# The last stage (multi-layer perceptron and layer norm) run inside layer 1's loop, 128 rows a step, at rows read from a table

## The edit

The phase of the last stage is taken out, with the barrier ahead of it. A table `starts` of row numbers is computed once on VectorE, in the first phase, from the groups' first nodes: window k + 1 starts 128 rows behind window k, but not beyond the first node of group k + 1, whose sums are still open. There are 198 windows (196 groups and 2 extra), so windows overlap and rows can be computed and stored more than once. A new helper `walk` drives SyncE, TensorE, ScalarE and VectorE over the groups and reads the row numbers into registers. In its step g TensorE sums group g, transposes window g - 4, makes the first product of window g - 5 and the second of window g - 6; VectorE marks group g, adds group g - 3, forms the hidden input of window g - 5, the leaky ReLU of g - 6 and the statistics of g - 7. The load of x1 for window g - 6 is issued in SyncE's step g. After the groups, steps without groups drain the windows, and a loop `left_over` does blocks of 128 rows that are left, as many as the chip has counted. The stage works on one bank of 128 rows at a time where it worked on pairs of blocks. The weights, biases and the computation per row are the same.

```diff
+def walk(eng, tag, groups, step, back, extra=0, wants=()):
+
+
+
+    loops = (groups - back) // U
+    pool = []
+
+    def part(j, steps, last):
+        held, used = [], 0
+        for table, width, lag, limit in wants:
+            lo, hi = max(steps[0] - lag, 0), min(last - lag, limit)
+            n = max(hi - lo, 0) * width
+            while len(pool) < used + n:
+                pool.append(eng.alloc_register(f"{tag}_{len(pool)}"))
+            regs, used = pool[used:used + n], used + n
+            if n:
+                eng.load(regs, table[0:1, bass.ds(lo * width if j is None else j * (U * width) + lo * width, n)])
+            held.append((lo, width, regs))
+
+        def near(k, g):
+            lo, width, regs = held[k]
+            return regs[(g.c - lo) * width:(g.c - lo + 1) * width]
+
+        for c in steps:
+            step(Group(j, c), near)
+
+    part(None, range(back), back)
+    with eng.Fori(0, loops) as j:
+        part(j, range(back, back + U), back + U)
+    part(None, range(back + U * loops, groups + extra + back), groups + extra + back)
...
+                passed, limits, step_on = (prod[:, :, :].rearrange("p t d -> p (t d)")[0:1, k:k + groups + EXTRA] for k in (0, 256, 512))
+                v.memset(limits, -float(nodes))
+                v.memset(step_on, -float(P))
+                link(v.memset(starts[:, 0:1], 0))
+                link(v.tensor_scalar(limits[:, 0:groups - 1], first_f[:, 1:groups], -1.0, None, ALU.mult))
+                link(v.tensor_tensor_scan(passed, step_on, limits, 0.0, ALU.add, ALU.max))
+                v.tensor_scalar(starts[:, 1:groups + EXTRA], passed[:, 0:groups + EXTRA - 1], -float(nodes - P), -1.0,
+                                ALU.max, ALU.mult)
+                rest = starts[:, groups + EXTRA + 1:groups + EXTRA + 2]
+                link(v.tensor_scalar(rest, passed[:, groups + EXTRA - 1:groups + EXTRA], float(nodes + P - 1), None, ALU.add))
+                link(v.tensor_scalar(rest, rest, 7, None, ALU.arith_shift_right))
+                link(v.tensor_copy(limits[:, 0:1], rest))
+                link(v.tensor_scalar(starts[:, groups + EXTRA:groups + EXTRA + 1], limits[:, 0:1], -float(P), float(nodes),
+                                     ALU.mult, ALU.add))
...
+        across_bank, z_bank, out_bank = ph[0][:, 1, :], ph[0][:, T // 2, :], ph[1][:, T // 2, :]
+        x1_slot = [relu_h[1][:, t, :] for t in range(U)]
+        hT_slot, h_slot = [relu_h[1][:, t, :] for t in (4, 5)], [relu_h[1][:, t, :] for t in (6, 7)]
+        out_slot = [relu_h[0][:, t, :] for t in range(2)]
+        windows = groups + EXTRA
+        left = starts[:, windows:windows + 2]
+
+        def in_range(g, n):
+            return g.j is not None or 0 <= g.c < n
+
+        def left_over(eng, tag, body):
+
+            span = [eng.alloc_register(f"{tag}_start"), eng.alloc_register(f"{tag}_count")]
+            n, n16 = eng.alloc_register(f"{tag}_n"), eng.alloc_register(f"{tag}_n16")
+            eng.load(span, left)
+            eng.reg_mov(n16, 16)
+
+            def one_window():
+                body(span[0], lambda: eng.snap(n, min_val=1, max_val=1 << 20), lambda: eng.snap(n16, min_val=1, max_val=1 << 20))
+                eng.reg_add(span[0], span[0], P)
+                eng.reg_add(n16, n16, 16)
+
+            further_windows(eng, n, span, one_window)
...
+                def rows_of(start):
+                    at = sp.snap(start, min_val=0, max_val=nodes - P)
+                    return bass.AP(x1_table.tensor, at * D, [[D, P], [1, D]])
...
-                with sp.Fori(0, groups // U - 1) as j:
-                    for s in range(U):
-                        load(Group(j, s))
-                for n in range(groups - U, groups):
-                    load(Group(None, n), min(P, -(-(edges - n * G) // T)))
+                def load_window(k, start):
+                    wait_alone(sp, sp_waits, S("x1_used"), k.times(1, 1))
+                    sp.dma_start(x1_slot[k.c % U], rows_of(start)).then_inc(S(f"x1_in{k.c % U}"), 16)
+
+                def step(g, near):
+                    if in_range(g, groups):
+                        load(g, P if g.j is not None else min(P, -(-(edges - g.c * G) // T)))
+                    if in_range(g + -6, windows):
+                        load_window(g + -6, near(0, g + -6)[0])
+
+                walk(sp, "sp1", groups, step, 6, EXTRA, [(starts, 1, 6, windows)])
...
-                    further_windows(pe, n, near(g), further)
+                    further_windows(pe, n, span, further)
                     pe.wait_ge(S("added"), g.times(1, 1))
                     pe.wait_ge(S("edge_made"), g.times(1, 1))
                     visit(banks[s], s, edge_buf[s]).then_inc(S("neigh_summed"), 1)
 
-                sweep(pe, groups, step, spans, 1)
+                def product_down(h, x1):
+                    pe.matmul(out_bank, ident[:, :], x1, start=True, stop=False)
+                    pe.matmul(out_bank, ident[:, :], b2[:, :], start=False, stop=False)
+                    return pe.matmul(out_bank, h, w2[:, :], start=False, stop=True)
+
+                def across(k):
+                    s = k.c % U
+                    pe.wait_ge(S(f"x1_in{s}"), k.use(16, 16))
+                    pe.wait_ge(S("hT_made"), k.times(1, 1))
+                    pe.transpose(across_bank, x1_slot[s], ident[:, :]).then_inc(S("x1_across"), 1)
+
+                def up(k):
+                    pe.wait_ge(S("hT_made"), k.times(1, 2))
+                    pe.wait_ge(S("act_made"), k.times(1, 1))
+                    pe.matmul(z_bank, w1[:, :], hT_slot[k.c % 2], start=True, stop=True).then_inc(S("z_made"), 1)
+
+                def down(k):
+                    pe.wait_ge(S("act_made"), k.times(1, 2))
+                    pe.wait_ge(S("normed"), k.times(1, 1))
+                    product_down(h_slot[k.c % 2], x1_slot[k.c % U]).then_inc(S("x1_used"), 1)
+
+                def step(g, near):
+                    if in_range(g, groups):
+                        sum_group(g, near(0, g))
+                    for stage, lag in ((across, 4), (up, 5), (down, 6)):
+                        if in_range(g + -lag, windows):
+                            stage(g + -lag)
+
+                walk(pe, "pe1", groups, step, 6, EXTRA, [(spans, 2, 0, groups)])
...
+                def out_rows(start):
+                    at = act.snap(start, min_val=0, max_val=nodes - P)
+                    return bass.AP(out.tensor, at * D, [[D, P], [1, D]])
+
+                def bias_to(of, ready):
+                    act.activation(of, z_bank, ACT.Identity, bias=b1[:, 0:1])
+                    act.activation(z_bank, z_bank, ACT.Identity, bias=b1[:, 0:1]).then_inc(S(ready), 1)
+
+                def root(st, ready):
+                    act.activation(st[:, 8:9], st[:, 7:8], ACT.Sqrt, bias=eps[:, 0:1]).then_inc(S(ready), 1)
+
+                def scale(of, st, ready):
+                    act.activation(of, out_bank, ACT.Identity, bias=st[:, 10:11], scale=st[:, 9:10]).then_inc(S(ready), 1)
+
+                def add_b1(k):
+                    act.wait_ge(S("z_made"), k.times(1, 3))
+                    act.wait_ge(S("x1_used"), k.times(1, 3))
+                    bias_to(h_slot[k.c % 2], "z_biased")
+
+                def finish(k, start):
+                    st = stat[k.c % 2][:, 0, :]
+                    act.wait_ge(S("f_var"), k.times(1, 1))
+                    root(st, "f_std")
+                    act.wait_ge(S("rows_out"), k.times(16, 16))
+                    act.wait_ge(S("f_offset"), k.times(1, 1))
+                    scale(out_slot[k.c % 2], st, "normed")
+                    wait_alone(act, act_waits, S("normed"), k.times(1, 2))
+                    wait_alone(act, act_waits, S("rows_out"), k.times(16, 32))
+                    act.dma_start(out_rows(start), out_slot[k.c % 2]).then_inc(S("rows_out"), 16)
+
+                def step(g, near):
+                    if in_range(g, windows):
+                        add_b1(g)
+                    if in_range(g + -1, windows):
+                        finish(g + -1, near(0, g + -1)[0])
+
+                walk(act, "act1", groups, step, 1, EXTRA, [(starts, 1, 1, windows)])
+                wait_alone(act, act_waits, S("rows_out"), 16 * windows + 32)
+                act.sem_inc(S("left_done"), 1)
...
+                def hidden(of, start, ready):
+                    v.scalar_tensor_tensor(of, across_bank, 2.0, nodes_from(start), ALU.mult, ALU.add).then_inc(S(ready), 1)
+
+                def leaky_of(of, ready):
+                    v.scalar_tensor_tensor(of, of, MLP_SLOPE, z_bank, ALU.mult, ALU.max).then_inc(S(ready), 1)
+
+                def h_in(k, start):
+                    wait_alone(v, v_waits, S("x1_across"), k.times(1, 1))
+                    wait_alone(v, v_waits, S("z_made"), k.times(1, 1))
+                    hidden(hT_slot[k.c % 2], start, "hT_made")
+
+                def leaky(k):
```

(120 more changed lines are left out.)

## What the kernel has to compute

```python
def _L1_gnn_ref(node_feat, edge_feat, src, dst, W1, b1, W2, b2):
    m = node_feat[src] + edge_feat
    neigh = jax.ops.segment_sum(m, dst, num_segments=node_feat.shape[0])
    h = 2.0 * node_feat + neigh
    h = h @ W1 + b1
    h = jnp.where(h > 0, h, 0.01 * h)
    return h @ W2 + b2
...
edge_index = jnp.stack([src, dst])
x = _layernorm(x + _L0_gnn_ref(x, edge_index, ...), axis=-1)
x = _layernorm(x + _L1_gnn_ref(x, edge_attr_128, src, dst, L1_gnn_W1, L1_gnn_b1, L1_gnn_W2, L1_gnn_b2), axis=-1)
return x
```

## The kernel as it stood

| what | value |
|---|---|
| time, median of 3 | 4597.95 us (4595.09 to 4600.14) |
| the profiled execution's own time | 4598.67 us |
| its span | 4596.9 us |
| PE busy | 3472.8 us (76%) |
| DVE busy | 2100.1 us (46%) |
| ACT busy | 585.6 us (13%) |
| POOL busy | 3145.5 us (68%) |

### Profiler output for the unedited kernel

One profiled execution on the slowest core, in us unless ns is written; L12 is line 12 of the kernel. 1 busy time (PEld: TensorE's weight loads), 2 busy tenths in 40 slices (PEclk: granted clock), 3 DMA queues, 4 the chain that ended last, 5 costly groups with the idle time before them and its releaser, 6 DMA issues. The chain is left out here.

```text
span 4596.9 us, 71382 instructions
## 1 busy us (share of the span) xinstructions
PE 3472.8 (76%) x18612; PEld 2609.2 (57%) x18613; DVE 2100.1 (46%) x6935; ACT 585.6 (13%) x1637; POOL 3145.5 (68%) x3295
## 2 busy tenths in 40 slices
PE   6899999999999999999686555555555555555559
PEld 4555556556556556556475555555555555555557
DVE  5567666766766766766475111111111111111117
ACT  4111111111111111111053000000000000000005
POOL 1777777777777777777334777777777777777750
PEclk9899999999999999999798777777777777777779
DMA  7544444444444444444345333333333333333323
GB/s 209 155 112 110 115 112 110 113 111 113 115 111 111 114 110 113 114 112 112 90 128 96 108 103 107 103 108 103 108 104 107 106 105 108 103 108 103 106 68 114
DMA packets 460317, 512.32 MB, mean 111 GB/s; under 512 B 179918, under 2 KB 360014, under 8 KB 460278
## 3 DMA queue, kind: packets, MB, share of 16 engines
q1 hardware_dynamic: 289410, 268.46, 20.6%
q0 software_dynamic: 100352, 208.93, 18.1%
q10 hardware_dynamic: 70516, 34.47, 2.6%
HBM read 464.25 MB, written 47.30 MB: 111 GB/s over the span
## 5 line engine op out<-in xcount | busy, mean ns | idle before, releaser
L516 POOL DMA_INDIRECT rows<-xl_table,src_idx x1568 | 1577.6, 1006 | 546.2 <-issue 530.1
L1091 POOL DMA_INDIRECT rows<-x_table,src_idx x1568 | 1480.2, 944 | 504.9 <-issue 477.5
L547 PE MATMUL ph<-node_of,xr_win 128*128 128x512 f32 x784 | 752.8, 1095 | 1.3 <-issue 1.3
L1105 PE MATMUL pA<-edge_of,dst_row 128*128 128x128 f32 x1568 | 330.4, 397 | 463.7 <-DMA rows<-x_table,src_idx 404.8
L1105 PE MATMUL pT<-node_of,dst_row 128*128 128x128 f32 x1568 | 325.6, 393 | 439.4 <-DMA rows<-x_table,src_idx 393.4
L1105 PEld LDWEIGHTS pA<-edge_of,dst_row 128*128 128x128 f32 x1568 | 308.1, 302 | 479.7 <-issue 479.7
L1105 PEld LDWEIGHTS pT<-node_of,dst_row 128*128 128x128 f32 x1568 | 304.0, 298 | 455.2 <-issue 455.2
L584 PE MATMUL pA<-wmsg,edge_of 128*128 128x136 f32 x3168 | 426.2, 289 | 7.1 <-DVE edge_of L801 6.6
L584 PEld LDWEIGHTS pA<-wmsg,edge_of 128*128 128x128 f32 x3168 | 386.0, 193 | 11.3 <-issue 7.9
L573 PE MATMUL pT<-att_heads,relu_h 128*128 128x56 f32 x3136 | 390.8, 278 | 1.3 <-DVE shifted L830 1.3
L659 ACT ACTIVATE relu_h<-ph 128x512 f32<-128x512 f32 x392 | 234.0, 597 | 1187.8 <-PE ph L547 1187.8
(11 more groups left out here) (169 smaller groups left out, 4107.2 us busy)
## 6 DMA issues: line engine op xcount, KB each, us to landing
dst_row<-in_dst SPq DMA_DIRECT2D x196, 513.0 KB
dst_row<-in_edge_attr SPq DMA_DIRECT2D x195, 512.0 KB, 3.6
rows<-xl_table,src_idx POOLq DMA_INDIRECT x1568
rows<-x_table,src_idx POOLq DMA_INDIRECT x1568, 2.5
sums_table<-win ACTq DMA_DIRECT2D x198, 68.0 KB
rows<-in_x SPq DMA_DIRECT2D x100, 128.0 KB, 2.3
xr_win<-xr_table SPq DMA_DIRECT2D x196, 64.0 KB
sums_table<-win ACTq DMA_DIRECT2D x1, 6868.0 KB
```

The lines of the kernel that those rows point to most:

```text
L516: pool.indirect_dma_start(rows[s][:, t, :], None, xl_table[:, :], bass.IndirectOffsetOnAxis(ap=src_idx[s][:, t:t + 1], axis=0))\
L547: return [pe.matmul(h[:, k:k + 4, :], xr_of[:, :], by_tile[:, k:k + 4, :], start=False, stop=stop) for k in range(0, T, 4)]
L1091: pool.indirect_dma_start(rows[s][:, t, 0:D], None, x1_table[:, :], bass.IndirectOffsetOnAxis(ap=src_idx[s][:, t:t + 1], axis=0))\
L1105: ins = pe.matmul(bank, m[:, t, :], one_hot[:, t, :], start=(k == 0 and t == 0), stop=(k == 1 and t == T - 1))
```

## A guess before measuring

GpSimd's gathers, 9.97 us a group, were taken to pace layer 1, hiding the last stage except its drain: 4597.9 - 116.4 + 36 + 5 + 4 + 5 = 4531.5, stated as 4530 us, range 4502 to 4572.

## Measured

New time over old: 0.9827, so faster.

The changed kernel takes 4517.59 us (median of 4, 4515.52 to 4521.29) against 4597.4 us: a ratio of 0.9827, 95% interval 0.981 to 0.9844, or 79.8 us less. The forecast was 4530 us. The profiled execution took 4521.29 us, its span is 4519.5 us.

A forecast was written before the change was run, and what follows sets the result against it.

The forecast's parts named there:

- The drain: After layer 1's sums: eight draining steps of 4.5 us, 36 us, plus about 5 us for the last store and end.
- The allowance of 5 us for the layer: Layer 1's loop: 5 us allowed over the layer, though GpSimd should keep its pace with the added steps.
- the table of starts: At the start, ahead of the first product: ten VectorE operations, most of them linked, cost about 4 us, an estimate.
- the forecast's starting point: Time of the kernel before from which the sum starts: 4597.9 us.
- GpSimd keeps its pace: Layer 1: gathers still take 9.97 us per group of eight; about 1.8 us added work fits in TensorE's and VectorE's free time.
- The strongest way to slower: Layer 1: VectorE's waiting step exceeds 9.97 us; 0.7 us more per group, 137 us, gives near 4665 us; slower 0.09.
- six of 0.24 us: Drain circle: six hand-overs of 0.24 us (product end to add) bring 2.5 us of durations near 4 us.
- The PSUM argument: Layer 1: new wide VectorE operations read PSUM, like one-hot operations that leave the gathers at 0.94 us.

## Afterwards

### Why the prediction was right, and which of its terms were off

**The main cause.** The forecast was 4530 us and the median measured is 4517.6. The stage that ran alone for 116.4 us at the end of the kernel now runs in the idle time of TensorE, VectorE and ScalarE while GpSimd issues layer 1's gathers; only its drain is left. Without the last stage the kernel before took 4482.5 us; the changed one takes 4517.6 us. With the same work in a loop behind the groups, and nothing else changed, it took 5254.0 us. So the new form is by itself far dearer than the old one (772 us against 116: 198 windows of 128 rows, stored 3.7 us apart and 4.4 us every fourth time, where the old form stored two blocks of 128 rows every 2.05 us), and the overlap hides all but 37 us of it.

**Where the sum was high.** The terms added up to 4531.5 us, 10.2 us above the profiled execution (4521.29 us, itself 3.7 us above the median). The drain was put 4 us too long (41 us for 37.05). The allowance of 5 us for the layer and 4 us for the table of starts were 9 us, and the last sum ended 3.5 us later than before, so 5.5 us too many. About 1.6 us more come from taking the stage's time off at its first load (4480.53) though the last sum ends at 4478.95. The profiled execution of the kernel before, 0.7 us slower than the forecast's starting point, takes 0.7 us off again.

**GpSimd keeps its pace: right.** The prediction took 9.97 us a group from the gathers and allowed 5 us over the layer; the added work a group it put near 1.8 us for TensorE and for VectorE. It is less: TensorE is at it for 1.17 us in the step from 3506.60 to 3507.77, and VectorE is busy for 1.18 us more a group. First to last gather took 1956.7 us before and 1959.6 us after; in the same kernel with eight windows more in the drain it took 1956.9 us. The steps inside the loop cost between nothing and 3 us. The trace shows why: the gathers follow each other at 0.30 us without waiting, while TensorE waits for their data for 640 us over the layer, 3.3 us a group (802 us before), and VectorE for TensorE's last product for 831 us, 4.2 us a group. The Trainium skill, page "Perfetto Trace Analysis", section "DMA Instruction — SWDGE (GPSIMD)", says that the end the profiler shows for such a DMA is the last written descriptor and not the arrival of the data. The trace agrees: the last gather is shown from 4457.71 us for 0.94 us, its data arrive 3.25 us behind that start.

**The strongest way to slower: real, but far off.** It was that VectorE's step, with its waits on TensorE and ScalarE, becomes longer than 9.97 us. With 3.7 us of VectorE work added to each step the time stayed within the spread (4521.7 us); with 7.5 us added it was 4999.3 us, 12.3 us a group. In that last run VectorE's step without the added work is 4.2 us, its wait on ScalarE's root included, and a stop of 3.15 us at every fourth step makes it 5.0 us a group. So the room is about 5 us a group (9.97 - 5.0, an estimate that lies between the two runs), and what fills it is the whole VectorE step in its order, not its busy time of 2.9 us.

**The drain: near in sum, off in its terms.** The prediction put eight steps at 4.5 us and 5 us for the last store and the end, 41 us in all. Measured are 37.05 us. The eight steps take 29.8 us (the second product begins with L1215, at 4482.62 us behind the last sum and at 4512.39 us for the last time), 3.7 us each, with one of 4.53 us whose cause was not followed. The other 7.3 us are the last window's products, statistics, scale and store, and the end. One turn of the circle, from the timeline of the changed kernel:

```profile
4508.69 0.76 PE L1215 MATMUL ph<-relu_h,ident 128*128 128x128 f32 x2 [1.26 <-ACT relu_h L1271]
...
4509.67 0.64 PE L1217 MATMUL ph<-w,relu_h 128*128 128x128 f32 x2
...
4510.35 0.30 DVE L1382 BATCH_NORM_STATS2 stat<-ph 128x6 f32<-128x128 f32 x1
4510.79 0.18 DVE L1384 BATCH_NORM_AGGREGATE stat<-stat 128x2 f32<-128x6 f32 x1
4511.01 0.29 ACT L1268 ACTIVATE stat<-stat,eps 128x1 f32<-128x1 f32 x1 [1.10 <-DVE stat L1384]
4511.34 0.16 DVE L1389 RECIPROCAL stat<-stat 128x1 f32<-128x1 f32 x1 [0.36 <-ACT stat L1268]
4511.53 0.16 DVE L1391 SCALAR_TENSOR_TENSOR stat<-stat 128x1 f32<-128x1 f32 x1
4511.79 0.46 ACT L1271 ACTIVATE relu_h<-ph,stat 128x128 f32<-128x128 f32 x1 [0.49 <-DVE stat L1391]
4512.39 0.77 PE L1215 MATMUL ph<-relu_h,ident 128*128 128x128 f32 x2 [2.08 <-ACT relu_h L1271]
```

The turn is 4512.39 - 4508.69 = 3.70 us. TensorE's part is 4508.69 to 4510.31, 1.62 us, and the six short instructions add 1.55 us: 3.17 us of work where the prediction had 2.5. TensorE's part is long because its granted clock is 0.50 there (1.2 GHz); the same products took 0.84 us at 4482.62, with the clock at 1.00. All the hand-overs together are the other 0.53 us, where the prediction had six of 0.24 us, 1.4 us, and 0.5 us of queueing. The 0.24 us was read between the modelled end of a matmul and an add of VectorE; it is no price for every hand-over. The two errors met by luck. That every step of the drain counts was confirmed by adding eight windows: 31.9 us more, stores 3.71 us apart.

A second path runs beside TensorE's products and is nearly as long, as a turn with TensorE at full clock (1.00 from 4485.5 to 4487) shows:

```profile
4485.70 0.46 PE L1215 MATMUL ph<-relu_h,ident 128*128 128x128 f32 x2 [1.35 <-ACT relu_h L1271]
...
4487.07 0.29 DVE L1368 SCALAR_TENSOR_TENSOR relu_h<-relu_h,ph 128x128 f32<-128x128 f32 x1 [1.12 <-ACT ph L1265]
4487.28 0.29 DVE L1382 BATCH_NORM_STATS2 stat<-ph 128x6 f32<-128x128 f32 x1
...
4489.32 0.76 PE L1215 MATMUL ph<-relu_h,ident 128*128 128x128 f32 x2 [1.35 <-ACT relu_h L1271]
```

It takes 3.62 us, hardly less than 3.70: VectorE's statistics stand behind the leaky ReLU of the next window, which waits for ScalarE's two activations, and start 1.58 us behind the product's start (1.66 us at the low clock). Nor does shortening this path alone help: with only one of the two activations the stores were still 3.70 us apart at the low clock. By these rows the turn falls only if both paths do; no run shortened both.

**The table of starts: about right.** The ten operations on VectorE were put at 4 us. The first gather of layer 0 starts at 108.2 to 109.7 us in the kernels with the table and at 105.7 and 106.4 us in those without, about 3 us apart; in the changed kernel against the kernel before it is 4.0 us. At layer 1's first gather the kernels with the table stand at 2498.1 to 2499.7 us and those without at 2495.8 and 2497.8, about 2 us apart. Where the difference of a microsecond goes was not followed.

**The PSUM argument: not needed.** The prediction said that the gathers are left alone because VectorE's new operations read PSUM. With the leaky ReLU reading both inputs from SBUF the mean of the gathers was 944 ns (945 ns in the changed kernel) and the time was 4520.9 us. The Trainium skill, page "SBUF — State Buffer", section "SBUF: two separate sides", says that VectorE and GpSimd share one pair of ports, and that VectorE takes it in a mode that uses two ports, or with two inputs from SBUF only against an operation of GpSimd that reads SBUF. The gather takes its row numbers from a tile in SBUF, and still two SBUF inputs of a scalar_tensor_tensor held up neither side in the run: its own mean was 293 ns, against 286 ns with one input in PSUM. By the second condition of this page of the Trainium skill a hold-up would be expected if the gather counts as an operation that reads SBUF; the run shows none for this pair, and the measurement decides. No run here put a two-port mode beside the gathers.

### What to carry to other kernels

When one engine paces a loop and the others idle, a stage's own time says little about what it costs inside that loop: here a form over six times dearer alone was the faster kernel by 80 us. Reckon instead the longest in-order chain of one step, waits on other engines included, against the pace of the limiting engine, and check how much can be added before that chain is longer (here about 5 us a group). What stays is the drain: steps of lag times the turn of the handshake circle, and one pass through the stage at the end. The lags and extra windows are what is left to shorten.

### What the runs showed that I had not expected

TensorE's granted clock was 0.50 (1.2 GHz) from 4490 to 4517 us in the drain, and from 4600 to 5200 us in the stage in a loop of its own, where TensorE was shown busy in 398 of 600 us; two matmuls of 128x128 took 0.77 us, against 0.39 us inside layer 1. Inside layer 1 the added products came with a rise of the granted clock from 0.76 to 0.82, and the mean matmul on the edge features fell from 397 to 371 ns. The layer did not become shorter by it (1956.7 and 1959.6 us from first to last gather), as TensorE waits for the gathers.
